# Attention in a one-core transformer kernel: score steps, masks, PSUM banks and the places of projections changed

## The diff under test

- `exponentials` and `score_t` go from 16 to 11 steps a group: tile 2 takes two heads a step, tile 3 all four. `score` keeps its 11 steps, and each step of either pass has one mask matmul with a broadcast mask, where each head had its own.
- The first pass rotates over three banks (1, 2, 3). Bank 0 takes every projection, the normalised input and the turned maxima, which are now turned one slot later, at step 1; bank 7 keeps the turned outputs. Semaphore waits keep the users of bank 0 apart.
- The query, key, value and output projections and the normalisation move to other slots, and attention begins one slot earlier and ends three later.
- DVE's rotation, rest and normalisation operations and ACT's piece copies are cut into halves; DVE's sine products go to GpSimd except those of the first batch; `turned` has one buffer for each side.
- In HBM a row of pieces is padded by 32 elements, the reads of the pieces name each head's row, and `read(near, 0)` is issued ahead of `rows(c + 1)`.

```diff
-        NST = SH4 * TILES
...
-        FIRST = -7
+        FIRST = -8
...
-        raw, turned = (part([P, 2, T]) for s in range(2))
+        raw = part([P, 2, T])
+        turned = [part([P, 2, T]) for s in range(2)]
...
         MAX_STEPS = [(0, [0, 1, 2, 3]), (1, [0, 1]), (1, [2, 3])] + [(n, [h]) for n in (2, 3) for h in range(SH4)]
-        NMAX = len(MAX_STEPS)
-        MAX_AT = {0: (0,), 1: (1,), 2: (2,), 3: (3, 4), 5: (5, 6), 7: (7, 8), 9: (9, 10)}
+        EXP_STEPS = [(n, [h]) for n in (0, 1) for h in range(SH4)] + [(2, [0, 1]), (2, [2, 3]), (3, [0, 1, 2, 3])]
+        NS = len(MAX_STEPS)
+        EXPS_TO = [4, 8, 10, 11]
+
+        def max_bank(m, r):
+            return bank[1 + (m * NS + r) % 3]
+
+        def exp_bank(c, r):
+            return bank[4 + (c * NS + r) % 2]
+
+        def clamp(n, last):
+            return max(0, min(n, last))
...
+            def maxima_left(c):
+
+                need(t, s["m3s"], clamp(c + 2, GROUPS))
...
+            def project_qk(n, c, i):
                 need(t, s["xnT"], (n + 1) * KT)
                 need(t, s["qkb"], n * 4 + i)
+                maxima_left(c)
                 for k in range(KT):
                     m = t.matmul(bank[0][:, :], wqkv[:, k, i * P:(i + 1) * P], xnT[:, k, :], start=(k == 0), stop=(k == KT - 1))
                 m.then_inc(s["qk"], 1)
 
-            def project_v(n, j):
+            def project_v(n, c, j):
                 need(t, s["xnT"], (n + 1) * KT)
                 need(t, s["vb"], n * TILES + j)
+                maxima_left(c)
+                need(t, s["qkb"], (n + 1) * 4)
                 for k in range(KT):
-                    m = t.matmul(bank[1][:, 0:E], xnT[:, k, j * P:(j + 1) * P], wqkv[:, k, 2 * E:3 * E],
+                    m = t.matmul(bank[0][:, 0:E], xnT[:, k, j * P:(j + 1) * P], wqkv[:, k, 2 * E:3 * E],
                                  start=(k == 0), stop=(k == KT - 1))
                 m.then_inc(s["v"], 1)
...
-                if r == 1:
-                    need(t, s["m3s"], m)
-                else:
-                    need(t, s["mx"], m * NMAX + max(r - 1, 0))
+                need(t, s["mx"], m * NS + r - 2)
+                ps = max_bank(m, r)
                 for c, h in enumerate(hs):
                     h += g * SH4
-                    o = c * w
-                    t.matmul(bank[2 + r % 2][:, o:o + w], QT[b % 2][0:STACK, h, n * P:(n + 1) * P], KTt[b % 2][0:STACK, h, 0:w],
+                    t.matmul(ps[:, c * w:(c + 1) * w], QT[b % 2][0:STACK, h, n * P:(n + 1) * P], KTt[b % 2][0:STACK, h, 0:w],
                              start=(c == 0), stop=False, skip_group_check=True)
-                    ins = t.matmul(bank[2 + r % 2][:, o + n * P:o + w], identb[:, :], mask_qk[:, :],
-                                   start=False, stop=True, skip_group_check=True)
-                ins.then_inc(s["s"], 1)
-
-            def turn_maxima(m):
+                diagonal = ps[:, 0:len(hs) * w].rearrange("p (h k) -> p h k", k=w)[:, :, n * P:w]
+                t.matmul(diagonal, identb[:, :], mask_qk[:, :].unsqueeze(1).to_broadcast([P, len(hs), P]),
+                         start=False, stop=True, skip_group_check=True).then_inc(s["s"], 1)
+
+            def turn_maxima(m, c):
+                b, g = divmod(c, SL)
                 need(t, s["m3"], m + 1)
+                if g == 0:
+                    need(t, s["x"], clamp(b - 1, B) * 2)
+                if g == 1:
+                    need(t, s["vb"], clamp(b + 2, B) * TILES)
+                    need(t, s["xnT"], clamp(b + 3, B) * KT)
+                if g == 2:
+                    need(t, s["qkb"], clamp(b + 2, B) * 4 + (2 if b + 2 < B else 0))
+                if g == 3:
+                    need(t, s["qkb"], clamp(b + 3, B) * 4)
                 for n in range(TILES):
-                    ins = t.transpose(psT(3)[0:3 * SH4, n * P:(n + 1) * P], m3[:, n, :, :].rearrange("p c h -> p (c h)"), identb[:, :])
+                    ins = t.transpose(psT(0)[0:3 * SH4, n * P:(n + 1) * P], m3[:, n, :, :].rearrange("p c h -> p (c h)"), identb[:, :])
                 ins.then_inc(s["m3T"], 1)
...
-                need(t, s["pexp"], c * NST + i - 1)
-                t.matmul(bank[4 + i % 2][:, 0:w], KTt[b % 2][0:ROWS, h, n * P:(n + 1) * P], QT[b % 2][0:ROWS, h, n * P:T],
-                         start=True, stop=False, skip_group_check=True)
-                m = t.matmul(bank[4 + i % 2][:, 0:P], identb[:, :], mask_kq[:, :],
-                             start=False, stop=True, skip_group_check=True)
-                m.then_inc(s["st"], 1)
+                need(t, s["pexp"], c * NS + r - 1)
+                ps = exp_bank(c, r)
+                for i, h in enumerate(hs):
+                    h += g * SH4
+                    t.matmul(ps[:, i * w:(i + 1) * w], KTt[b % 2][0:ROWS, h, n * P:(n + 1) * P], QT[b % 2][0:ROWS, h, n * P:T],
+                             start=(i == 0), stop=False, skip_group_check=True)
+                diagonal = ps[:, 0:len(hs) * w].rearrange("p (h q) -> p h q", q=w)[:, :, 0:P]
+                t.matmul(diagonal, identb[:, :], mask_kq[:, :].unsqueeze(1).to_broadcast([P, len(hs), P]),
+                         start=False, stop=True, skip_group_check=True).then_inc(s["st"], 1)
 
             def values(c, k):
                 b, g = divmod(c, SL)
-                need(t, s["pexp"], c * NST + SH4 * (k + 1))
+                need(t, s["pexp"], c * NS + EXPS_TO[k])
...
-                near, far = batch_of(c, 1), batch_of(c, 2)
-                for i in range(NST):
+                last, near, far = batch_of(c, -1), batch_of(c, 1), batch_of(c, 2)
+                for r in range(NS):
                     if 0 <= c < GROUPS:
-                        score_t(c, i)
-                    if i == 1 and 1 <= c:
-                        values(c - 1, 3)
+                        score_t(c, r)
+                        if r in (5, 9):
+                            values(c, (r - 5) // 4)
+                    if 1 <= c <= GROUPS and r < 2:
+                        values(c - 1, 2 + r)
                     if 0 <= c + LEAD < GROUPS:
-                        for r in MAX_AT.get(i, ()):
-                            score(c + LEAD, r)
-                        if i == 14:
-                            turn_maxima(c + LEAD)
-                    if i == 5 and 1 <= c:
+                        score(c + LEAD, r)
+                    if 0 <= c + 1 < GROUPS and r == 1:
+                        turn_maxima(c + 1, c)
+                    if 1 <= c <= GROUPS and r == 5:
                         turn_back(c - 1)
-                    if 0 <= c < GROUPS and i in (6, 10, 13):
-                        values(c, (6, 10, 13).index(i))
-                    if g == 0 and SL <= c:
-                        if i in (8, 9):
-                            turn_out(c // SL - 1, i - 8)
-                        if i in (11, 14):
-                            project_out(c // SL - 1, (i - 11) // 3)
-                    if g == 1 and near is not None and i in (4, 6, 8, 10):
-                        project_v(near, (i - 4) // 2)
-                    if g == 1 and far is not None and i == 15:
-                        normal(far)
-                    if g == 2 and far is not None and i in (8, 11):
-                        project_qk(far, (i - 8) // 3)
-                    if g == 3 and far is not None and i in (8, 11):
-                        project_qk(far, 2 + (i - 8) // 3)
+                    if g == 0:
+                        if near is not None and r in (2, 3, 4, 6):
+                            project_v(near, c, (2, 3, 4, 6).index(r))
+                        if last is not None and r in (7, 9):
+                            turn_out(last, (r - 7) // 2)
+                        if far is not None and r in (8, 10):
+                            normal(far, c, (r - 8) // 2)
+                    if g == 1 and far is not None and r in (3, 6):
+                        project_qk(far, c, (r - 3) // 3)
+                    if g == 2 and far is not None and r in (3, 6):
+                        project_qk(far, c, 2 + (r - 3) // 3)
+                    if g == 3 and last is not None and r in (3, 7):
+                        project_out(last, c, (r - 3) // 4)
...
-                a.activation(PT[:, h, OFF[n]:OFF[n] + w], bank[4 + i % 2][:, 0:w], ACT.Exp,
+                a.activation(PT[:, hs[0]:hs[0] + len(hs), OFF[n]:OFF[n] + w],
+                             exp_bank(c, r)[:, 0:len(hs) * w].rearrange("p (h q) -> p h q", q=w), ACT.Exp,
                              scale=float(D) ** -0.5).then_inc(s["pexp"], 1)
...
+            def rope(n, side, o):
                 u = 2 * n + side
                 need(v, s["by_sin"], u + 1)
                 need(v, s["by_cos"], u + 1)
-                v.tensor_tensor(turned[:, 0, :], raw[:, 0, :], turned[:, 0, :], ALU.subtract)
-                v.tensor_tensor(turned[:, 1, :], raw[:, 1, :], turned[:, 1, :], ALU.add).then_inc(s["rope"], 1)
-
-            def rest(n, side):
```

(175 more changed lines are left out.)

110 lines of the change are left out of this document (49 added, 61 removed).

## What the kernel has to compute

```python
q = rope(proj(Wq, bq))
k = rope(proj(Wk, bk))
v = proj(Wv, bv)
attn = jnp.einsum('bhqd,bhkd->bhqk', q, k) * scale
attn = jnp.where(causal, -jnp.inf, attn)
attn_weights = jax.nn.softmax(attn, axis=-1)
out = jnp.einsum('bhqk,bhkd->bhqd', attn_weights, v)
out = out.transpose(0, 2, 1, 3).reshape(b, s, E)
return jnp.einsum('bse,fe->bsf', out, Wo) + bo
...
x = x + 0.5 * _L0_ffn_ref(_layernorm(x, axis=-1), ...)
x = x + _L0_attn_ref(_layernorm(x, axis=-1), ...)
x = x + 0.5 * _L0_ffn_ref(_layernorm(x, axis=-1), ...)
```

## Baseline

| | |
|---|---|
| time, median of 3 | 2449.46 us (2448.39 to 2454.27) |
| profiled execution: its own time, span | 2453.95 us, 2452.1 us |
| mean granted TensorE clock over the span | 0.933 |
| busy share of the span: PE, DVE, ACT, POOL | 84%, 52%, 35%, 32% |
| second pass's score matmuls, first and second line of `score_t` | L1102, L1104 |
| first pass's score matmuls, first and second line of `score` | L1083, L1085 |

### Its profile

The page is one execution under the profiler, slowest core; times in us unless marked ns, Lnnn a source line. Parts: engine busy times, 40 slices in busy tenths (PEclk is TensorE's granted clock), DMA queues, the critical chain, the costliest instruction groups (busy, mean ns, idle before and its releaser), DMA issues. The chain is left out here.

```text
span 2452.1 us, 41093 instructions
## 1 busy us (share of the span) xinstructions
PE 2062.8 (84%) x10168; PEld 1294.7 (53%) x10169; DVE 1278.1 (52%) x3920; ACT 867.2 (35%) x2122; POOL 788.3 (32%) x755
## 2 busy tenths in 40 slices
PE   7999999998964888888887989999999996744465
PEld 4556777775532444444443555677777653433342
DVE  5543333334753666666653643333333576679775
ACT  1113333333731555555554111333333561113211
POOL 4775333334021212222100577433333102122220
PEclk9999999999975999999999999999999998876688
DMA  9523333332524444433330623333333450000001
GB/s 314 167 109 121 106 106 105 102 106 94 180 77 69 79 79 79 78 62 57 62 57 25 228 106 109 119 104 106 102 105 106 136 172 0 0 1 0 0 0 69
DMA packets 110565, 226.77 MB, mean 92 GB/s; under 512 B 21399, under 2 KB 76183, under 8 KB 108055
## 3 DMA queue, kind: packets, MB, share of 16 engines
q1 hardware_dynamic: 81814, 147.25, 24.5%
q0 software_dynamic: 27648, 77.89, 8.5%
q10 hardware_dynamic: 992, 0.27, 0.0%
HBM read 128.08 MB, written 96.86 MB: 92 GB/s over the span
## 5 line engine op out<-in xcount | busy, mean ns | idle before, releaser
L836 POOL DMA_INDIRECT choices_out<-work x288 | 276.1, 959 | 463.9 <-DVE work L791 454.4
L721 PE MATMUL bank<-w,work 128*128 x1152 | 391.8, 463 | 0.0
L738 PE MATMUL bank<-w,work 88*128 x1152 | 296.1, 379 | 0.0
L1235 ACT ACTIVATE work<-bank 128x256 f32<-128x256 f32 (+3 forms) x512 | 215.2, 435 | 216.3 <-PE bank L1104 212.9
L1322 DVE TENSOR_REDUCE work<-bank 128x1 f32<-128x384 f32 (+3 forms) x352 | 215.4, 638 | 136.1 <-PE bank L1085 133.2
L721 PEld LDWEIGHTS bank<-w,work 128*128 128x128 f32 x1152 | 196.0, 190 | 64.8 <-issue 0.2
L405 PE MATMUL bank<-work,w 128*128 128x512 f32 x440 | 207.2, 623 | 1.5 <-ACT work L470 0.8
L738 PEld LDWEIGHTS bank<-w,work 88*128 88x128 f32 x1152 | 195.7, 190 | 15.8
L420 PE MATMUL bank<-ws,work 128*128 128x256 f32 (+1 forms) x768 | 195.4, 400 | 6.3 <-DVE work L668 6.3
L755 ACT ACTIVATE work<-bank 128x256 f32<-128x256 f32 x288 | 110.3, 383 | 241.1 <-PE bank L704 222.3
L787 DVE TENSOR_TENSOR work<-work,bank 128x176 f32<-128x176 f32 x288 | 97.3, 338 | 186.1 <-ACT work L764 183.4
(11 more groups left out here) (217 smaller groups left out, 3354.4 us busy)
## 6 DMA issues: line engine op xcount, KB each, us to landing
work<-slots_in SPq DMA_DIRECT2D x288, 136.0 KB, 2.3
work<-choices_out SPq DMA_DIRECT2D x64, 512.0 KB, 4.1
w<-pieces SPq DMA_DIRECT2D x96, 256.0 KB, 9.2
pieces<-work SPq DMA_DIRECT2D x48, 256.0 KB, 3.0
w<-in_w SPq DMA_DIRECT2D x2, 5632.0 KB
w<-in_w SPq DMA_DIRECT2D x2, 2816.0 KB
choices_out<-work POOLq DMA_INDIRECT x288
X<-in_L_attn_x SPq DMA_DIRECT2D x8, 512.0 KB, 10.0
```

The lines of the kernel that those rows point to most:

```text
L721: m = t.matmul(bank[2 + r % 2][:, 0:2 * I], xT[:, r % 2, k * P:(k + 1) * P], w13[:, k, bass.ds(expert[r] * (2 * I), 2 * I)], start=(k == 0 ...
L738: m = t.matmul(bank[6 + h][:, 0:E], hT[:, h, c * P:(c + 1) * P], w2[0:HK, c, bass.ds(expert[r - 2] * E, E)], start=(c == 0), stop=(c == 1))
L836: g.indirect_dma_start(YT[:, :], bass.IndirectOffsetOnAxis(yidx[:, (r - 2) % UNROLL:(r - 2) % UNROLL + 1], 0), ys[:, q, :], None).then_inc ...
L1235: a.activation(PT[:, h, OFF[n]:OFF[n] + w], bank[4 + i % 2][:, 0:w], ACT.Exp, scale=float(D) ** -0.5).then_inc(s["pexp"], 1)
```

## Timing with the edit

Slower: a run takes 0.69% more time than it did.

The changed kernel takes 2469.8 us (median of 5, 2467.0 to 2473.4) against 2450.6 us: a ratio of 1.0069, 95% interval 1.0055 to 1.0082. It is slower by some 19 us, outside the range that was given. The second pass's first matmul starts at 799.4 us (800.9 us before), its last one at 1346.8 us (1329.4 us), and the last addition into X at 1362.0 us (1342.5 us), so the loss lies in the stretch of the 32 groups and not in the start-up.

What follows compares the result with a forecast made beforehand. Attention's two passes were taken to run at TensorE's pace at the full clock. Gains of 36, 19 and 4 us less 7 us gave 52 us off 2450.6 us: 2397 us, 8 times in 10 between 2362 and 2438.

Steps and rivals of the forecast that it cites:

- TensorE's 66 us of idle time: Attention stage, 800 to 1310 us: TensorE idle about 66 us, mostly at hand-offs from DVE and ACT; 36 us would return.
- 320 masks at 0.06 us: Both attention passes: one mask a step removes 10 mask matmuls in each of 32 groups, saving 19 us.
- a shorter start-up: Start-up: shorter rotation steps may give 4 us.
- the term of 7 us: Sine products on GpSimd and projections through a single bank add waits of some 7 us.
- the old waits: TensorE's weight loads waited 76.2 us for DVE's reduction, 12.1 for ACT's maxima copy, 75.1 for ACT's exponential; causes removed.
- The third bank: Maxima pass: a third bank lets TensorE run a step further ahead of DVE, part of the 36 us.
- The strongest way to the other side: Maxima's rows, behind the pieces' first reads, hold one group per batch 9.2 us: 64 us, giving 2462 us; slower 0.11.

## Review

### Why the prediction was wrong

The prediction was a sum: a little over half of TensorE's 66 us of idle time back (36 us), 320 masks at 0.06 us (19 us), a shorter start-up (4 us), less 7 us for what the change adds. That gave 52 us faster, 2397 us; the kernel became about 19 us slower, 2469.8 us.

- **The step that failed is the term of 7 us** for the sine products on GpSimd and the projections through one bank. It was put down as some more waiting, with no row behind its size. With GpSimd's sine, cosine and last-piece products of all batches but the first cut to 16 columns (the rest left out), and nothing else touched, the changed kernel took 2400.1 us: these products cost it 70 us. A cut of the cosine and last-piece products gave the kernel before 17 us (2436.5 us, with its sines whole on DVE). So some 50 us are what the change brought, less whatever the sines on DVE cost the kernel before, which no run shows.
- **The main cause: long GpSimd products hold up short DVE operations that TensorE waits for.** The change puts sines, cosines and last pieces at the end of a slot, where DVE splits the maxima in operations on 16 elements. The cast of the split took 1037 ns in the mean (230 ns before) and up to 2347 ns; TensorE stood still for 47.9 us before the turning of the maxima (1.4 us before). With the products cut these were 188 ns and 1.2 us. With all products whole, the sines put back on DVE and one last piece put ahead of a cosine product, the kernel took 2429.6 us, 40 us less (34 by the ratios), though DVE had more to do.
- This agrees with the Trainium skill, "SBUF — State Buffer", section "Who interferes with whom": GpSimd and DVE share a pair of SBUF ports that one instruction holds to its end, and DVE operations with two SBUF inputs, or casts and copies in a two-port mode, contend for it. The trace agrees: a cast and a subtraction of 16 elements ended within 0.04 us of the GpSimd products that they met. By that section reductions never contend. Here those out of PSUM kept their mean (639 ns, 638 ns before).
- **The clock was left out of the sum, and the loss shows there.** The idle time that the sum wanted to halve was 59.4 us before and 57.8 us after in the steady 450 us: the old waits went, new ones came. But the granted clock was 1.00 before and 0.89 after, which is 99 us at 1.2 GHz. After a pause of 4.28 us at one turning it was seen at half for more than 5 us with TensorE fully busy; after one of 1.33 us it was at half for some 14 us, while the kernel before kept 1.00 with waits of up to 1.6 us. So it isn't the length of one pause alone; the rest is open. With the products cut the clock was 0.97 and the idle time 33.6 us. An estimate from these rows, with TensorE taken as busy at half clock, puts some 36 of the 70 us down to the clock and some 24 us to pauses; no run separates them.
- **The v projections through one bank cost more than their share too.** TensorE waited 26.7 us before them (9.0 us before), since DVE emptied bank 0 behind a reduction. With the v bias ahead of that reduction the wait was 12.9 us and the kernel took 2447.5 us, 22 us less (19 by the ratios). That they share the bank with the other projections is not shown to matter: before, they had a single bank, too, but stood further apart. No run combines this with the sines on DVE, so whether the gains add up is not shown.
- **The masks were worth nothing that shows, not 19 us.** With one mask for each head put back (on the kernel with short GpSimd products) the time was 2398.8 us against 2400.1 us. A weight load of 99 ns that overlaps other work was no measure of what leaving it out saves.
- **The third bank was worth nothing that shows either**, on the same kernel: 2398.2 us with two. Waits of the first pass's weight loads for DVE did fall, from 76.2 us before to 44.7 us, but with short products they were 45.9 us with three banks and 51.2 us with two.
- **That 2400.1 us lies near the forecast 2397 us is no proof of the sum.** With short GpSimd products in both, the change saves 2436.5 - 2400.1 = 36 us (33 by the ratios), not 52, and in that the sine products are left out of the changed kernel alone. At most some 12 us of it are the joined exponentials (2411.2 us with 16 steps, with overlapping intervals). The rest lies in the other parts (turned maxima in a bank of their own, halved operations, other slots), or in parts that stand in for each other; no run here takes these apart.
- **The start-up gave 1.5 us, not 4**: the second pass begins at 799.4 us instead of 800.9 us.
- The strongest way to the other side had been that the maxima's rows land late behind the reads of the pieces, for 64 us. It was not the cause: TensorE's matmuls waited 4.5 us for these rows in the stretch of the 32 groups. It appears as the next limit where the rest is faster, 16.3 us at 7 places with the products cut.

### What to carry to other kernels

Before work moves to an idle GpSimd, look at which DVE operations will run beside it and who waits for them: a 16-element operation that takes 0.17 us alone can take as long as the GpSimd product it meets, and moving the last pieces behind the split here only moved the meeting to the rotation (0.68 to 2.53 us). Where TensorE works in order and close to full, look at the granted clock beside the idle time: here the same idle time, placed otherwise, came with a clock of 1.00 in one kernel and 0.89 in the other. Count a removed, overlapped instruction as nothing until a run shows otherwise.

### What was not expected of the hardware

DVE's cast of 128 x 16 elements ran from 169 to 2347 ns in one kernel, and a subtraction of the same size from 174 to 2044 ns. With the last pieces moved behind the split, a DVE subtraction of 128 x 512 elements took 2.53 us where it takes 0.68 us alone. The v bias put ahead of the reduction of the same step moved the whole kernel by 22 us (19 by the ratios). And 58 us of idle time went with a clock of 0.89 where 59 us had gone with 1.00.
